# Selective scan of a Mamba block: drives shared out anew, D's term and the gate moved

**Profile.** The page is one execution under the profiler, slowest core; times in us unless marked ns, Lnnn a source line. Parts: engine busy times, 40 slices in busy tenths (PEclk is TensorE's granted clock), DMA queues, the critical chain, the costliest instruction groups (busy, mean ns, idle before and its releaser), DMA issues. The chain is left out here.

```text
span 1240.2 us, 17233 instructions; the slowest of 8 cores (1219.9 to 1240.2 us)
## 1 busy us (share of the span) xinstructions
PE 1066.1 (86%) x6110; PEld 555.1 (45%) x6110; DVE 995.7 (80%) x999; ACT 697.2 (56%) x1196; POOL 511.0 (41%) x434
## 2 busy tenths in 40 slices
PE   5898988878887877679997899786789999999997
PEld 2333333333333323258887344432345555555553
DVE  0899999999999999823554989544989999999990
ACT  4654555555555553223553024512439989999997
POOL 0697989898989899800000011104520000000000
PEclk9787879898989888856998799788989999999999
DMA  5342434343534454311223700000420000000000
GB/s 125 92 88 68 102 79 102 85 105 80 103 85 100 81 102 88 67 45 18 36 40 45 225 1 0 1 0 1 104 49 2 2 10 2 1 10 2 10 2 10
DMA packets 61085, 67.17 MB, mean 54 GB/s; under 512 B 34555, under 2 KB 37320, under 8 KB 60360
## 3 DMA queue, kind: packets, MB, share of 16 engines
q1 hardware_dynamic: 60360, 65.94, 24.1%
q10 hardware_dynamic: 640, 0.13, 0.1%
HBM read 55.56 MB, written 3.67 MB: 48 GB/s over the span
## 5 line engine op out<-in xcount | busy, mean ns | idle before, releaser
L262 POOL TENSOR_TENSOR mb_weighted<-mb_states,mb_c_row 128x512 f32<-128x512 f32 x256 | 327.5, 1308 | 50.5 <-DVE mb_states L606 33.6
L461 PE MATMUL mb_y<-mb_weighted,mb_ident 128*128 128x512 f32 x512 | 289.0, 688 | 56.5 <-POOL mb_weighted L262 36.8
L1810 DVE TENSOR_REDUCE at_unit_max<-at_shared 128x1 f32<-128x1024 f32 x256 | 294.6, 1213 | 11.0 <-PE at_shared L1690 10.1
L1609 ACT ACTIVATE at_probs<-at_scores 128x512 f16<-128x512 f32 x512 | 274.6, 605 | 17.9 <-PE at_scores L1718 10.9
L606 DVE TENSOR_TENSOR_SCAN mb_states<-mb_decay,mb_carry,mb_slots 128x512 f32<-128x512 f32 x192 | 235.3, 1267 | 10.0
L461 PEld LDWEIGHTS mb_y<-mb_weighted,mb_ident 128*128 128x128 f32 x512 | 106.6, 216 | 194.5 <-POOL mb_weighted L262 80.7
L1718 PE MATMUL at_scores<-at_q_stack,at_k_stack 97*128 97x512 f16 x512 | 184.1, 382 | 0.1
L341 ACT ACTIVATE mb_slots<-mb_delta,mb_A 128x512 f32<-128x512 f32 x64 | 41.6, 682 | 221.6 <-DVE mb_states L606 221.6
L1729 PEld LDWEIGHTS at_out<-at_v_stack,at_probs 128*128 128x128 f16 x2048 | 115.6, 97 | 101.3 <-ACT at_probs L1609 31.6
L1690 PE MATMUL at_shared<-at_k_stack,at_q_stack 96*128 96x512 f16 x512 | 155.4, 385 | 3.3 <-DVE at_unit_max L1810 2.6
L1729 PE MATMUL at_out<-at_v_stack,at_probs 128*128 128x65 f16 x2048 | 143.5, 193 | 5.0 <-ACT at_summed L1616 4.3
(11 more groups left out here) (212 smaller groups left out, 1270.0 us busy)
## 6 DMA issues: line engine op xcount, KB each, us to landing
mb_c_row<-bc_rows SPq DMA_DIRECT2D x128, 256.0 KB, 3.9
mb_b_row<-bc_rows SPq DMA_DIRECT2D x32, 256.0 KB, 4.2
at_k_stack<-at_k_parts SPq DMA_DIRECT2D x24, 128.0 KB, 2.3
x<-fr_outbuf SPq DMA_DIRECT2D x16, 128.0 KB, 2.2
dk_xpad<-x SPq DMA_DIRECT2D x16, 128.0 KB
ak_sin<-in_sin_table SPq DMA_DIRECT2D x1, 2048.0 KB, 10.9
ak_cos<-in_cos_table SPq DMA_DIRECT2D x1, 2048.0 KB, 14.5
image<-mb_outbuf SPq DMA_DIRECT2D x120, 16.0 KB, 3.5
```

The source lines that it names most:

```text
L262: pool.tensor_tensor(weighted[:, n % 2, dt, :], states[:, dt, n, :], c_sb[:, s % C_ROWS, :], ALU.mult).then_inc(weighted_ready, 1)
L461: pe.matmul(y_ps[:, dt, :], ident_sb[:, :], weighted[:, n % 2, dt, :], start=n == 0, stop=n == STATES - 1).then_inc(summed, 1)
L1609: last = act.activation(probs[:, g % PROBS, j * T:(j + 1) * T], bank, ACT.Exp)
L1810: dve.tensor_reduce(unit_max[:, blk % 2, q_tile, span:span + 1], shared[:, bank, :], AX.X, ALU.max).then_inc(freed[bank], 1)
```

**Old kernel.**

| what | value |
|---|---|
| time, median of 3 runs | 1241.46 us (1239.98 to 1242.62) |
| profiled execution, its own time | 1242.07 us |
| span of its slowest core | 1240.2 us |
| busy over the span: PE, DVE, ACT, POOL | 1066.1, 995.7, 697.2, 511.0 us |
| 200 to 300 us (inside the scan): PE, DVE, ACT, POOL busy of 100 us | 80.56, 97.82, 51.42, 92.30 |
| 300 to 400 us (inside the scan): PE, DVE, ACT, POOL busy of 100 us | 81.82, 97.62, 54.92, 92.67 |
| scan stage, first drive to last gate product of POOL | 35.99 to 527.02 us |
| the last chunk's end: last scan ends, last row of output made | 521.90, 530.58 us |

**Reference program.**

```python
# layer 0 of four; B=4, C=128, L=64*64=4096, D_INNER=256, D_STATE=16, DT_RANK=8
xc    = silu(conv4(xs) + conv_b)                 # [L, 256]
dt_r, Bm, Cm = split(xc @ x_proj_w.T)            # 8, 16, 16 columns
delta = softplus(dt_r @ dt_proj_w.T + dt_proj_b)
A     = -exp(A_log)                              # [256, 16]
def step(hprev, (dt_t, B_t, C_t, x_t)):
    dA = exp(dt_t[:, :, None] * A)
    hn = dA * hprev + (dt_t * x_t)[:, :, None] * B_t[:, None, :]
    return hn, einsum('bdn,bn->bd', hn, C_t)
y   = scan(step, 0, ...) + xc * D
y   = y * silu(zg)
out = y @ out_proj_w.T + x
# layers 1 to 3: resampling filters, a dynamic convolution, attention
```

**Patch.** Five states of sixteen, (2, 5, 8, 11, 14), have their drives made by POOL where four had, (3, 7, 11, 15). D's term is added by PE: ACT makes two diagonal matrices of D once, and each sum in PSUM begins with diag(D) times the convolution's output. The gate is applied by DVE, one product of 1024 columns that reads the sum from PSUM and writes what is projected; DVE's two operations for D's term and POOL's two gate products are gone. du is one product of 1024 columns instead of two of 512. The copy of the carries to a tile of their own is gone: a scan starts from the last column of the same state of the chunk before.

```diff
--- before.py
+++ after.py
@@ -31,7 +31,7 @@
     DTR = 3 * BC
     DECAYS = 3
     C_ROWS = 4
-    POOL_STATES = (3, 7, 11, 15)
+    POOL_STATES = (2, 5, 8, 11, 14)
     POOL_LEAD = 3
     UNITS = CHUNKS * STATES
 
@@ -86,7 +86,7 @@
         pool_drive = sb("pool_drive", [128, 2, DT, T])
         weighted = sb("weighted", [128, 2, DT, T])
         states = sb("states", [128, DT, STATES, T])
-        carry = sb("carry", [128, DT, STATES])
+        zero, diag_D = sb("zero", [128, 1]), sb("diag_D", [128, DT, 128])
         skip = sb("skip", [128, DT, T])
         outbuf = sb("outbuf", [C, T])
 
@@ -113,8 +113,8 @@
 
         drive_ready, pool_drive_ready, scanned, weighted_ready, summed = (
             sem("drive_ready"), sem("pool_drive_ready"), sem("scanned"), sem("weighted_ready"), sem("summed"))
-        carried = sem("carried")
-        skip_ready, gated_ready, out_ps, out_ready = sem("skip_ready"), sem("gated_ready"), sem("out_ps"), sem("out_ready")
+        zeroed = sem("zeroed")
+        gated_ready, out_ps, out_ready = sem("gated_ready"), sem("out_ps"), sem("out_ready")
         block = ctx.enter_context(nc.Block())
 
         def chunk_pairs(engine, body, start):
@@ -127,7 +127,7 @@
 
 
         SUM_LAG = 3
-        SKIP_AT, GATE_AT, PROJECT_AT, FINISH_AT = 1, 1, 3, 5
+        SKIP_AT, PROJECT_AT, FINISH_AT = 1, 3, 5
         SILU_AT, SILU_GATE_AT, BC_AT, HIGH_AT, REMAINDER_AT, MIDDLE_AT, LOW_AT, DT_AT = 2, 3, 4, 5, 6, 7, 7, 7
         SOFTPLUS_AT, LOG_AT, DELTA_AT, DU_AT = 8, 9, 10, 12
         CONV_AT = [9, 9, 10, 11, 12, 13, 14, 15]
@@ -226,13 +226,6 @@
                     pool.tensor_tensor(delta[:, par, dt, :], sp_max[:, dt, :], sp_log[:, dt, :],
                                        ALU.add).then_inc(delta_ready, 1)
 
-            def apply_gate(k, par):
-                for dt in range(DT):
-                    pool.wait_ge(skip_ready, k * DT + dt + 1)
-                    pool.wait_ge(gate_ready, k * DT + dt + 1)
-                    pool.tensor_tensor(skip[:, dt, :], skip[:, dt, :], gate[:, par, dt, :],
-                                       ALU.mult).then_inc(gated_ready, 1)
-
             softplus_sum(0, 0)
 
             def drive(u):
@@ -265,11 +258,8 @@
                             drive(s + POOL_LEAD)
                         if n == DELTA_AT and not (last and par == 1):
                             softplus_sum(k + 1, 1 - par)
-                        if n == GATE_AT and not (first and par == 0):
-                            apply_gate(k - 1, 1 - par)
             
             chunk_pairs(pool, body, nothing)
-            apply_gate(BATCH * CHUNKS - 1, 1)
 
         @block.scalar
         def _(act):
@@ -280,19 +270,21 @@
             act.activation(A_sb[:, :, :], A_sb[:, :, :], ACT.Exp).then_inc(setup_act, 1)
             act.activation(pick[:, :, :], pick32[:, 0:STATES].rearrange("p (n o) -> p n o", o=1).broadcast_to([DTR, STATES, 128]),
                            ACT.Copy).then_inc(setup_act, 1)
+            for dt in range(DT):
+                act.activation(diag_D[:, dt, :], ident_sb[:, :], ACT.Copy, scale=Dv[:, dt:dt + 1]).then_inc(setup_act, 1)
             act.wait_ge(setup_dve, 2)
 
             def take_conv(k, par, dt, early):
                 act.wait_ge(conv_ps, k * DT + dt + 1)
                 if early is False:
-                    act.wait_ge(skip_ready, (k - 1) * DT)
+                    act.wait_ge(gated_ready, k - 1)
                 act.activation(conv_out[:, par, dt, :], front_ps[:, dt, :], ACT.Silu,
                                bias=cb[:, dt:dt + 1]).then_inc(conv_ready, 1)
 
             def take_gate(k, par, dt, early):
                 act.wait_ge(gate_ps, k * DT + dt + 1)
                 if early is False:
-                    act.wait_ge(gated_ready, (k - 1) * DT)
+                    act.wait_ge(gated_ready, k - 1)
                 act.activation(gate[:, par, dt, :], front_ps[:, dt, :], ACT.Silu).then_inc(gate_ready, 1)
 
             def take_high(k, par):
@@ -430,7 +422,7 @@
                               rank_rows[:, :], start=True, stop=True).then_inc(dt_ps, 1)
 
             def project(k, ends):
-                pe.wait_ge(gated_ready, (k + 1) * DT)
+                pe.wait_ge(gated_ready, k + 1)
                 if not ends:
                     pe.wait_ge(gate_ready, (k + 3) * DT)
                 else:
@@ -455,10 +447,13 @@
 
                 s, dt = divmod(product, DT)
                 k, n = divmod(s, STATES)
-                if n == 0 and k:
-                    pe.wait_ge(skip_ready, (k - 1) * DT + dt + 1)
+                if n == 0:
+                    if k:
+                        pe.wait_ge(gated_ready, k)
+                    pe.wait_ge(conv_ready, k * DT + dt + 1)
+                    pe.matmul(y_ps[:, dt, :], diag_D[:, dt, :], conv_out[:, k % 2, dt, :], start=True, stop=False)
                 pe.wait_ge(weighted_ready, product + 1)
-                pe.matmul(y_ps[:, dt, :], ident_sb[:, :], weighted[:, n % 2, dt, :], start=n == 0,
+                pe.matmul(y_ps[:, dt, :], ident_sb[:, :], weighted[:, n % 2, dt, :], start=False,
                           stop=n == STATES - 1).then_inc(summed, 1)
 
             def front_step(b, c, k, par, n, early):
@@ -474,7 +469,7 @@
                 front_step(0, 0, 0, 0, n, True)
                 if n == SILU_AT:
                     gates(0, 0, 0)
-            pe.wait_ge(setup_act, 3)
+            pe.wait_ge(setup_act, 5)
             rows(0, 0, 0)
             for step in range(DT * CONV):
                 if SECOND_CONV_AT[step] < 0:
@@ -537,19 +532,17 @@
                                   ALU.subtract).then_inc(low_ready, 1)
 
             def make_du(k, par):
-                for dt in range(DT):
-                    dve.wait_ge(delta_ready, k * DT + dt + 1)
-                    dve.wait_ge(conv_ready, k * DT + dt + 1)
-                    dve.tensor_tensor(du[:, par, dt, :], delta[:, par, dt, :], conv_out[:, par, dt, :],
-                                      ALU.mult).then_inc(du_ready, 1)
-
-            def add_skip(k, par):
-
-                for dt in range(DT):
-                    dve.wait_ge(summed, (k + 1) * STATES * DT - (DT - 1 - dt))
-                    dve.wait_ge(out_ps, k)
-                    dve.scalar_tensor_tensor(skip[:, dt, :], conv_out[:, par, dt, :], Dv[:, dt:dt + 1], y_ps[:, dt, :],
-                                             ALU.mult, ALU.add).then_inc(skip_ready, 1)
+                dve.wait_ge(delta_ready, (k + 1) * DT)
+                dve.wait_ge(conv_ready, (k + 1) * DT)
+                dve.tensor_tensor(du[:, par, :, :], delta[:, par, :, :], conv_out[:, par, :, :],
+                                  ALU.mult).then_inc(du_ready, DT)
+
+            def apply_gate(k, par):
+
+                dve.wait_ge(summed, (k + 1) * STATES * DT)
+                dve.wait_ge(gate_ready, (k + 1) * DT)
+                dve.wait_ge(out_ps, k)
+                dve.tensor_tensor(skip[:, :, :], y_ps[:, :, :], gate[:, par, :, :], ALU.mult).then_inc(gated_ready, 1)
 
             def finish(k):
 
@@ -572,8 +565,8 @@
                 front_step(0, 0, n)
 
             def start(b, more):
-                dve.wait_ge(carried, b * (CHUNKS + 1))
-                dve.memset(carry[:, :, :], 0.0).then_inc(carried, 1)
+                dve.memset(zero[:, :], 0.0).then_inc(zeroed, 1)
+                dve.wait_ge(zeroed, 1)
 
             def body(b, c, first, last):
                 for par in range(2):
@@ -584,8 +577,6 @@
                         prepare_filters(dve)
                     for n in range(STATES):
                         s = k * STATES + n
-                        if n == 0:
-                            dve.wait_ge(carried, b * (CHUNKS + 1) + c + par + 1)
                         if pooled(s):
                             p = pooled_before(s)
                             factors, drives = slots[:, s % 2, :, :], pool_drive[:, p % 2, :, :]
@@ -603,21 +594,22 @@
                                 dve.wait_ge(pool_drive_ready, p * DT + dt + 1)
                             else:
                                 dve.wait_ge(drive_ready, d + 1)
+                            if k:
+                                dve.wait_ge(scanned, (s - STATES) * DT + dt + 1)
+                            carry = states[:, dt, n, T - 1:T] if k else zero[:, :]
                             dve.tensor_tensor_scan(out=states[:, dt, n, :], data0=factors[:, dt, :],
-                                                   data1=drives[:, dt, :], initial=carry[:, dt, n:n + 1],
+                                                   data1=drives[:, dt, :], initial=carry,
                                                    op0=ALU.mult, op1=ALU.add).then_inc(scanned, 1)
                         if not final:
                             front_step(k + 1, 1 - par, n)
                         if not (first and par == 0):
                             if n == SKIP_AT:
-                                add_skip(k - 1, 1 - par)
```

(5 more changed lines are left out.)

**Forecast.** DVE, busy nearly 98 of every 100 us between 200 and 400 us, was taken to set the pace. 1241.5 - 17 (DVE's work) - 0.5 (start and end) + 2.5 (waits) gave about 1226.5 us, between 1219 and 1235.

**Effect.** Run time went down by 0.57%.

The changed kernel took 1236.2 us, the median of 20 runs, where the kernel before took 1242.04 us in 20 runs beside it: a ratio of 0.9943, 95% interval 0.992 to 0.9967, about 7 us less (the medians of all 20 differ by 5.8 us). The forecast was 1226.5 us, between 1219 and 1235. The profiled execution of the changed kernel took 1246.21 us, above its median; its slowest core had a span of 1244.4 us.

A forecast was written before the change was run, and what follows sets the result against it.

The forecast's parts named there:

- DVE sets the pace and loses 2.1 us of work a chunk, 17 us in all: On DVE, each chunk: one drive fewer 1.21 us, no carries' copy 0.42, D's term 0.25 less, du 0.15 less.
- All but 2 to 3 us of that shortens the scan: Between states 2 and 14, tight engine order and PE's start behind the whole gate give back 2 to 3 us in waits.
- POOL keeps up: POOL gains two 1.27 us drives, loses two 1.28 us gate products: near 57 us a chunk, which shrinks to about 59.5.
- What follows the scan is unmoved: Code behind the scan stage: never stated in the prediction, whose sum has no term for a change in its time.
- Slower through POOL, 1251 us: its waits do not shrink with the chunk, and PE's late start of each sum adds 1 us: POOL's 42 us of waits between 60 and 520 us stay; POOL sets about 63 us a chunk; chance of slower 0.04.

**Why the prediction was too low.**

The kernel took 1236.2 us where 1226.5 had been forecast. The change took the forecast work off DVE, but the scan stage did not get shorter, because DVE spent what it gained waiting for rows of B that stand too late in PE's list: 22 us more of such waits. The 7 us that the kernel did gain come from the stage behind it, where fewer cores had a stretch of half clock. Faster was forecast and faster was measured, but by another path: that agreement is luck.

**DVE sets the pace and loses 2.1 us of work a chunk, 17 us in all.** Right in size: its busy time in the first 530 us fell from 476.7 to 456.6 us, 20.1 us (19.4 us up to 537 us). The one du product saved more than taken, 2.77 to 1.57 us instead of 2.6. The reading behind that term, that a product of two SBUF tiles goes by the column, was wrong: one half of du took as little as 0.68 us in the kernel before, and the whole 1.23 us in the first chunk, with POOL idle, so that about half of the 1.385 us was time lost beside POOL's work.

**All but 2 to 3 us of that shortens the scan.** This step failed. It had named the place, that PE starts a new sum only after the whole gate and B's row for state 3 comes barely in time, and gave it too small a size. DVE's waits for B's rows rose from 4.8 to 26.9 us, 22 us, as much as its work had shrunk, and the last row of the scan stage was made at 531.0 us where it had been 528.8. The cause is the order of PE's list. PE stops at the first product of a new sum until DVE has read the old one. Behind that stop stand a diagonal and an identity product of the first half and then the row for state 3, and behind those of the second half and another product the row for state 4; the new choice of states makes DVE want both rows at once. A second stop, at a product of the sum that waits for POOL, does the same to the row for state 15 (6.7 of 29.9 us on the slowest core).

Two kernels show it that make the du product only in the first two chunks. With every row moved ahead of one more product of the sum, so that the row for state 3 stands ahead of the stop, DVE's waits fell from 32.7 to 12.8 us and the scan ended at 511.8 instead of 526.4 us, with the same work on PE. Each part of the change adds its share: five states alone on the kernel before had 10.0 us of waits, the changed kernel with four states 15.3 us, without the diagonal products 15.1 us, and all together 26.9 us. PE's clock makes the waits longer: its granted clock was 0.58 in the 3.5 us after a gate, and cores with a mean of 0.88 in the stage had 28.7 to 30.3 us of waits, those with 0.92 or 0.93 had 22.0 to 25.0 us. It is not what the new order changed: with the row moved ahead and the du product in every chunk the clock there was as low, 0.57, and the waits were 12.5 us.

**POOL keeps up.** Right as to its own work; in the changed kernel DVE's main wait was for PE, and POOL itself waited 29.2 us for PE's sums, where it had waited 11.4 us.

**What follows the scan is unmoved.** The sum had this silently, and it was the second failure, in the other direction. From the scan's last row to the end, untouched code, a core of the two profiled executions took either 691 to 694 us or, with PE at half clock for some 40 us after the pause between the stages, 707 to 711 us. Four of eight cores had the long form in the profiled execution before, one in the one after. The kernel's time is that of its slowest core, so the measured 7 us come from here and not from the scan, whose stage ended 2 us later. The spans of the cores in the other runs agree: in 29 runs of the kernel before 124 of 232 cores took 1232 us or more, in 14 of the changed kernel 7 of 112 did, and the mean of the shorter ones was 1223.1 and 1222.5 us. What makes a core regain full clock at 545 us or after 580 us, and why fewer cores were late in the changed kernel, was not tested. The Trainium skill, "TensorE: Matmul & The Clock Gate", section "What's actually happening", says that an idle PE is throttled to half and activity releases it: both forms agree with the first half of that, and the long one shows 30 us of a busy PE at half clock.

**Slower through POOL, 1251 us: its waits do not shrink with the chunk, and PE's late start of each sum adds 1 us.** Its two conditions came true in part: POOL's waits on the slowest core grew from 42.4 to 49.3 us, and PE did start late. But the scan stage ended 2 us later and not some 10 us, and with the rows moved ahead in the kernel without most of du it ended 14.6 us earlier at the same work of POOL, so POOL's work did not set the pace. A neighbour of this path is real: with B's row ahead and du kept, POOL's unbroken runs held du up and the kernel took 1.0087 of the time before.

**What to carry to other kernels.**

When work leaves the engine that sets the pace, look at what each in-order helper has standing behind its longest wait: a product that costs 1 us in PE's list cost DVE a wait in every chunk, because the operand that DVE wanted next stood behind it. Put the short producer of the next operand ahead of the product that waits, and look again: here that halved DVE's waits, but in the whole kernel it moved du into an unbroken run of POOL's and the kernel took 1.0087 of the time before; the scan stage gained by it only with du left out from the third chunk on. And compare stage by stage on every core before crediting a change with a gain in the slowest core's time: here the stage that was changed got no shorter, and a stage that was not gave some 16 us on some cores.

**What was not expected of the hardware.**

A DVE product of two SBUF tiles of 1024 columns, 1.23 us with POOL idle, took 1.57 us in the changed kernel and, with the rows moved ahead in PE's list, 7.31 us while POOL ran one operation after the other on SBUF tiles; it ended 1.1 us after POOL's first pause. POOL loses by it as well: its two drives beside the 1.57 us product took 3.49 us instead of 2.50. Products with one operand in PSUM kept their 1.20 to 1.23 us throughout. The Trainium skill, "SBUF — State Buffer", section "Who interferes with whom", says that a DVE instruction with two SBUF inputs contends with a GpSimd instruction that reads SBUF, and that the later of the two waits for the whole of the other. The trace agrees on who contends. It differs on how long: DVE did not get in after one operation of POOL (1.24 us) but stood through five, though in the changed kernel it did get in between two. What decides this was not found, and here it turned a change of order in PE's list into 33 us more of du (43.5 instead of 10.9 us).
